# TensorE's program for attention heads 1 to 6, written out instead of looped

## The chip, the core and the metric

The kernel runs on one core of a Trainium2 chip. The core has five engines that run programs of their own and meet at semaphores: TensorE (PE: matmuls and weight loads), VectorE (DVE), ScalarE (ACT), GpSimd (POOL) and SyncE (SP, which here issues the DMAs). The metric is the device time of one execution in microseconds, as the median of several runs.

## The reference

The input is 2048 rows `x` of 256 values and a sparse matrix `adj` of 2048 x 2048. Two parts are added to `x`: graph attention with 8 heads, whose logits get `adj` as a bias and as a mask, and a layer of two experts picked out of eight for the whole set of rows.

```python
q = (x @ Wq).reshape(h, n, d); k = ...; v = ...
a = einsum('hnd,hmd->hnm', q, k) * scale + adj + adj
a = where(adj == 0, -1000000.0, a)
a = where(adj == 0, 0.0, softmax(a))
x = x + (einsum('hnm,hmd->hnd', a, v) reshaped to n rows) @ Wout
...
x = x + sum over the two picked experts of weight * (gelu(x @ w1 + b1) @ w2 + b2)
```

The rows are layer-normalised ahead of each part. `reshape(h, n, d)` without a transpose means that head h works on rows 256 h to 256 h + 255 of `x`, each of which yields eight positions.

## The kernel before, in words

**Numbers.** Every 32-bit operand is split into two 16-bit parts, `hi` and `lo`, and a product is three matmuls (hi x hi, hi x lo, lo x hi; the function `three`, L463 to L465). ACT makes `hi` by a copy, DVE makes `lo` by subtraction. So a matrix that PE has left in PSUM passes through ACT (`copy_proj`, L677), then DVE (`split_proj`, L860), before PE can take it as an operand.

**One head of PE** (`head`, L570). It runs `scores(h, 0)`: 24 matmuls into PSUM banks 0 to 3. Then `values_out` (L500): sixteen groups of 12 matmuls in the order `VO_ORDER`, which begins v0, v1, v2, ("o",0), v3, ("o",1). A "v" group projects the values of one column of the head, an "o" group multiplies such a projection by the output weights. Each group has its bank by `VO_BANKS` (4, 5, 0, 1, 2, 3, ...), and waits for the bank's former content: a group on bank 0 or 1 for the first half of the score reduction (`logits_ready`, L508), an "o" group besides for the split of its "v" group (`proj_split`, L517). After `scores(h, 1)` come fourteen steps of `scores(h, t)` and `weigh(h, t - 2)`; `weigh` (L549) multiplies the transposed probabilities by `vo`, 32 matmuls (L560, L562). At the end stand the keys and queries of the next head (`keys_queries`) and `weigh` of the last two tiles, so that a head's last matmul is one of L562 and the next head's first is one of L463, a score.

**The other engines.** DVE reduces each half of a score tile with the bias and a running maximum (`bias_half`, L874, then the negated maximum, L880), splits projections (L860), makes `p_lo` (L893), and adds the weighed rows (`add_rows`, L907 and L911), which is also the last that it does in a head. ACT copies projections (L677), exponentiates (L682, released by the negated maximum), copies `p_hi` (L697) and the second half of each weighed tile (`copy_out`, L704). SP reloads the bias tiles from memory (L330, released by the negated maximum) and transposes the probabilities by DMA (L341, L346). POOL has one small power operation a head.

**Loops.** Head 0 and head 7 are written out on every engine, as they carry the start and the end of neighbouring stages. Heads 1 to 6 are a hardware loop on every engine (`pe.Fori`, `act.Fori`, `dve.Fori`, `sp.Fori`, all from 1 to H - 1, six turns, so five jumps back; POOL loops from 2 to H). In the loop the head's number is a register: wait thresholds such as `h * PJ + PJ` and the slice of the output weights (L525) are computed from it. The experts' part has a loop of its own on PE (`pe.Fori(1, NQ - 1)`, two turns of `quarter`), far shorter in code than a head.

Of the kernel before, what the change touches and what calls it, by code (L numbers as in the profile page):

```python
# [26 lines left out]
def graph_attention_moe(nc, x, adj, wq, wk, wv, wout, gate_w, gate_b, w1, b1, w2, b2, out, bias_dram):  # L27
    N, D = x.shape
    H = wq.shape[1] // D
    E, _, F = w1.shape  # L30
    TOP = 2
    DC = D // P
# [11 lines left out]
    with ExitStack() as ctx:  # L44
# [267 lines left out]
        def _(sp):  # L312
# [36 lines left out]
            for i in range(NW):  # L349
                src, st, _, _ = piece(i)  # L350
                sp.dma_start(st, src).then_inc(piece_loaded(i)[0], 16)
                if i == 7:
                    for t in range(2):
                        load_adj(t)
# [10 lines left out]
            for t in range(NT):  # L365
                if t >= NT - 2:
                    if t == NT - 2:
                        for k in range(2):
                            sp.wait_ge(bias_stored[k], 8 * NT)
                    load_bias(t, t + 2 - NT)  # L370
                move_probs(t, t)
                if t + 2 < NT:
                    store_bias(t + 2)
                if t + 4 < NT:
                    load_adj(t + 4)
                if 1 <= t <= NL:
                    i = NW + t - 1
                    if t > 1:
                        sp.wait_ge(wo_split, t)
                    src, st, _, _ = piece(i)  # L380
                    sp.dma_start(st, src).then_inc(wo_loaded, 16)
# [79 lines left out]
        def _(pe):  # L461
# [108 lines left out]
            def head(h, first, last):  # L570
                scores(h, 0)
                values_out(h, first)
                scores(h, 1)
                for t in range(2, NT):
                    scores(h, t)
                    weigh(h, t - 2)
                    if t == 8 and not last:
                        transpose_rows(XT_BANK, x_norm, 2 * h + 4)
                if last:
                    pe.wait_ge(logits_ready, 2 * H * NT)  # L580
                    for g in range(6):
                        x2_group(g)
                else:
                    keys_queries(h + 1, False)
                weigh(h, NT - 2)
                weigh(h, NT - 1)
# [2 lines left out]
            transpose_rows(XT_BANK, x_norm, 2)  # L589
            keys_queries(0, True)  # L590
            head(0, True, False)
            with pe.Fori(1, H - 1) as h:
                head(h, False, False)
            head(H - 1, False, True)

# [509 lines left out]
```

## Time and profile before

| what | us |
|---|---|
| median of 3 runs | 1981.36 |
| lowest and highest | 1981.05, 1981.86 |
| profiled execution, own time | 1981.59 |
| its span, first to last instruction | 1979.8 |
| PE busy | 1873.4 |
| DVE busy | 1208.0 |
| ACT busy | 788.8 |

A row of the timeline gives the start in us from the span's start, the duration, the engine, the line, the operation, the tile written and the tile read, the shape and how many instructions stand in the row. In brackets stands the idle time of the engine ahead of it and what ended it; "issue" is a wait for nothing that the profile shows. Matmuls overlap, and their ends are modelled: in an unbroken sequence one starts before the modelled end of the one before, so starts are the safer measure. A row of the DMA view gives a queue, its kind, its packets, the megabytes and the share of the time of 16 DMA engines; the queues named "instruction" bring program code to the engines.

### The profile page before, as it was taken

How to read it: one execution, taken by the hardware profiler on the slowest of the kernel's cores; microseconds unless marked ns; L12 is line 12 of the kernel's file. 1: busy time of each engine (PE TensorE's matmuls, PEld its weight loads, DVE VectorE, ACT ScalarE, POOL GpSimd, SP SyncE). 2: the span in 40 equal slices, each digit the busy share in tenths (PEclk: the TensorE clock that was granted, in tenths of full speed). 3: DMA queues.
4: the chain of work that ended last, by engine and by line, in shares of the span. 5: the costliest groups of instructions: out<-in, count | busy, mean ns of one | idle time of the engine just before them, and what ended most of it. 6: DMA issues, size and time to landing. Idle time of an engine off the chain costs nothing.

```text
span 1979.8 us, 32205 instructions
## 1 busy us (share of the span) xinstructions
PE 1873.4 (95%) x11473; PEld 1130.1 (57%) x11473; DVE 1208.0 (61%) x2102; ACT 788.8 (40%) x1014; POOL 135.9 (7%) x80
## 2 busy tenths in 40 slices
PE   6877799999999999999999999999999999887999
PEld 4533357555755566556655675557555764444666
DVE  6777974665466546665566546654665466667544
ACT  4423244444344435444444434443344343343322
POOL 2243320000000000000000000000000001113000
PEclk9988999999999999999999999999999999998999
DMA  8469881898279836985399719982798367752000
GB/s 284 129 187 244 236 211 44 204 209 205 55 170 212 200 81 148 214 197 128 86 222 205 176 45 214 211 202 57 172 211 204 78 144 171 171 131 88 12 11 22
DMA packets 578084, 306.33 MB, mean 155 GB/s; under 512 B 544116, under 2 KB 556422, under 8 KB 559494
## 3 DMA queue, kind: packets, MB, share of 16 engines
q1 hardware_dynamic: 577926, 304.18, 63.8%
q8 instruction: 104, 1.70, 0.3%
q14 instruction: 54, 0.44, 0.1%
HBM read 151.01 MB, written 18.87 MB: 86 GB/s over the span
## 4 chain that ended last, share of the span: by engine, by line
PE 78%; DVE 10%; issue 8%; ACT 2%; DMA 1%; SPq 1%; DVEq 0%; POOL 0%; ACTq 0%
PE psum L560 17%; PE psum L463 17%; PE psum L464 17%; PE psum L465 17%; PE psum L562 9%; DVE p_lo L893 3%; DVE logits L874 3%; ACT p_hi L697 1%; DMA adj_raw<-in_adj 1%; DVE bias L927 1%; DVE rows L911 1%; DVE out_sum L907 0%; SPq L341 0%; DVE stats L811 0%; ACT logits L682 0%
## 5 line engine op out<-in xcount | busy, mean ns | idle before, releaser
L560 PE MATMUL psum<-vo,pT 128*128 128x512 f16 x2048 | 678.6, 382 | 22.2 <-DMA pT<-p_lo 22.2
L893 DVE TENSOR_TENSOR p_lo<-logits,p_hi 128x1024 f16<-128x1024 f32 x256 | 344.2, 1380 | 369.2 <-ACT p_hi L697 344.5
L562 PE MATMUL psum<-vo,pT 128*128 128x256 f16 x2048 | 561.3, 274 | 0.0
L682 ACT ACTIVATE logits<-logits,negmax 128x2048 f32<-128x2048 f32 x128 | 256.2, 2002 | 721.1 <-DVE negmax L880 721.1
L463 PE MATMUL psum<-k_mem,q_mem 128*128 128x512 f16 x1024 | 392.0, 383 | 49.4 <-DVE max_a L874 19.2
L464 PE MATMUL psum<-k_mem,q_mem 128*128 128x512 f16 x1024 | 391.9, 383 | 0.0
L465 PE MATMUL psum<-k_mem,q_mem 128*128 128x512 f16 x1024 | 391.5, 382 | 0.0
L560 PEld LDWEIGHTS psum<-vo,pT 128*128 128x128 f16 x2048 | 201.5, 98 | 267.8 <-issue 30.0
L697 ACT ACTIVATE p_hi<-logits 128x1024 f16<-128x1024 f32 x256 | 257.3, 1049 | 47.3 <-ACT logits L682 22.1
L562 PEld LDWEIGHTS psum<-vo,pT 128*128 128x128 f16 x2048 | 201.4, 98 | 35.7
L463 PE MATMUL psum<-xT_hi,w_parts 128*128 128x256 f16 x768 | 211.1, 275 | 6.3 <-issue 4.9
L464 PE MATMUL psum<-xT_lo,w_parts 128*128 128x256 f16 x768 | 211.1, 275 | 0.0
L465 PE MATMUL psum<-xT_hi,w_parts 128*128 128x256 f16 x768 | 210.9, 275 | 0.0
L463 PEld LDWEIGHTS psum<-k_mem,q_mem 128*128 128x128 f16 x1024 | 100.8, 98 | 178.1 <-issue 63.8
L874 DVE CUSTOM_DVE_ANT_0 logits<-psum,bias 128x1024 f32<-128x1024 f32 x128 | 156.7, 1224 | 53.1 <-PE psum L465 25.4
L874 DVE CUSTOM_DVE_ANT_0 logits<-psum,bias,max_a 128x1024 f32<-128x1024 f32 x128 | 164.0, 1281 | 29.9 <-PE psum L465 27.3
L465 PEld LDWEIGHTS psum<-k_mem,q_mem 128*128 128x128 f16 x1024 | 101.0, 99 | 123.5 <-issue 4.6
L464 PEld LDWEIGHTS psum<-k_mem,q_mem 128*128 128x128 f16 x1024 | 100.9, 98 | 108.6 <-issue 3.8
L433 POOL TENSOR_TENSOR ln_r<-ln_v,minus_half 128x1 f32<-128x1 f32 (+1 forms) x24 | 14.4, 599 | 1376.6 <-DVE ln_v L819 1376.5
L437 POOL TENSOR_TENSOR bias<-bias,adj_raw 128x2048 f32<-128x2048 f32 x16 | 92.9, 5803 | 169.6 <-DVE bias L927 169.6
L907 DVE TENSOR_TENSOR out_sum<-psum,out_lo 128x256 f32<-128x256 f32 x128 | 53.8, 420 | 60.5 <-ACT out_lo L704 60.5
L778 ACT ACTIVATE adj_raw<-psum,b1T 128x512 f32<-128x512 f32 x64 | 44.0, 687 | 117.1 <-PE psum L465 116.1
(120 smaller groups left out, 1847.5 us busy)
## 6 DMA issues: line engine op xcount, KB each, us to landing
bias<-bias_tiles SPq DMA_DIRECT2D x112, 1024.0 KB, 4.8
adj_raw<-in_adj SPq DMA_DIRECT2D x16, 1024.0 KB, 7.6
bias_tiles<-bias SPq DMA_DIRECT2D x16, 1024.0 KB, 5.2
pT<-p_hi SPq DMA_TRANSPOSE x256, 3.4
pT<-p_lo SPq DMA_TRANSPOSE x256, 3.2
x_raw<-in_x SPq DMA_DIRECT2D x8, 256.0 KB, 2.7
rows<-in_x SPq DMA_DIRECT2D x2, 1024.0 KB, 15.2
logits<-in_L_ffn_w SPq DMA_DIRECT2D x8, 256.0 KB, 3.5
```

Source lines behind the costliest of these rows:

```text
L437: nc.gpsimd.tensor_tensor(by_position(bias[:, t % 2]), by_position(bias[:, t % 2]), by_column(adj_raw[:, t % 2]), ALU.add).then_inc(bias_m ...
L463: nc.tensor.matmul(o, a_hi, b_hi, start=first, stop=False)
L464: nc.tensor.matmul(o, a_hi, b_lo, start=False, stop=False)
L465: return nc.tensor.matmul(o, a_lo, b_hi, start=False, stop=last)
L560: nc.tensor.matmul(o, pT[:, slot, 0, b], vo[:, b].rearrange("p a d -> p (a d)"), start=(b == 0), stop=False)
L562: mm = nc.tensor.matmul(o[:, D:2 * D], pT[:, slot, 1, b], vo[:, b, 0], start=False, stop=(b == NT - 1))
L682: nc.scalar.activation(logits[:, par], logits[:, par], ACT.Exp, bias=negmax[:, par:par + 1], scale=1.0, accum_out=rowsum[:, par:par + 1]). ...
L697: nc.scalar.activation(p_hi[:, cols], logits[:, t % 2, cols], ACT.Copy).then_inc(p_hi_ready, 1)
L778: nc.scalar.activation(hid[:, n % 2], bank(n % 2), ACT.Gelu, bias=b1T[:, n:n + 1], scale=1.0 / W_SCALE).then_inc(gelu_ready, 1)
L874: nc.vector.tensor_tensor_reduce(logits[:, par, cols], psum[:, 2 * half:2 * half + 2].rearrange("p b n -> p (b n)"), bias[:, par, cols], 2 ...
L893: nc.vector.tensor_tensor(p_lo[:, cols], logits[:, t % 2, cols], p_hi[:, cols], ALU.subtract).then_inc(p_lo_ready, 1)
L907: nc.vector.tensor_tensor(out_sum[:], bank(OUT0 + par)[:, 0:D], out_lo[:, par], ALU.add).then_inc(sums_made, 1)
```

## The change

PE's loop over heads 1 to 6 becomes a Python loop: the program is emitted six times, and the head's number is a constant in each. The matmuls and their order, operands and waits are the same. The loops of ACT, DVE, SP and POOL stay.

```diff
             keys_queries(0, True)
             head(0, True, False)
-            with pe.Fori(1, H - 1) as h:
+            for h in range(1, H - 1):
                 head(h, False, False)
             head(H - 1, False, True)
```

## Rows read from the trace of the kernel before

**Rows 1.** The page, busy time of each engine: us, share of span, instructions

```profile
PE 1873.4 (95%) x11473; PEld 1130.1 (57%) x11473; DVE 1208.0 (61%) x2102; ACT 788.8 (40%) x1014; POOL 135.9 (7%) x80
```

**Rows 2.** Waits, PE, 320 to 1580 us: waiter, releaser, us in total, times, longest

```profile
PE psum L463 <- issue: 4.5, 5, 1.1
```

**Rows 3.** Timeline, PE, the boundary from head 1 to head 2

```profile
525.01 0.27 PE L562 MATMUL psum<-vo,pT 128*128 128x256 f16 x1
526.42 0.38 PE L463 MATMUL psum<-k_mem,q_mem 128*128 128x512 f16 x1 [1.14 <-issue]
```

**Rows 4.** Timeline, PE, first score matmul of heads 3, 4, 5 and 6

```profile
735.67 0.38 PE L463 MATMUL psum<-k_mem,q_mem 128*128 128x512 f16 x1 [0.65 <-issue]
...
945.25 0.38 PE L463 MATMUL psum<-k_mem,q_mem 128*128 128x512 f16 x1 [0.98 <-issue]
...
1154.90 0.38 PE L463 MATMUL psum<-k_mem,q_mem 128*128 128x512 f16 x1 [1.06 <-issue]
...
1364.14 0.38 PE L463 MATMUL psum<-k_mem,q_mem 128*128 128x512 f16 x1 [0.65 <-issue]
```

**Rows 5.** Timeline, PE, boundary from head 0 to 1, first score of head 7

```profile
316.58 0.27 PE L562 MATMUL psum<-vo,pT 128*128 128x256 f16 x1
316.69 0.38 PE L463 MATMUL psum<-k_mem,q_mem 128*128 128x512 f16 x1
...
1572.58 0.38 PE L463 MATMUL psum<-k_mem,q_mem 128*128 128x512 f16 x1
```

**Rows 6.** DMA view: 942 to 947 us; 526 to 532 us; 314.6 to 323.5 us

```profile
q8 instruction: 2, 0.03, 2.9%
...
q14 instruction: 3, 0.02, 1.7%
...
DMA  0000000000000000000000000000000000000000
```

**Rows 7.** Timeline, PE, the jump back of the loop in the experts' part

```profile
1893.27 0.27 PE L465 MATMUL psum<-w_parts,pT 128*128 128x256 f16 x1
1893.38 0.38 PE L463 MATMUL psum<-q_mem,w_parts 128*128 x1
```

**Rows 8.** Timeline, DVE, the boundary from head 1 to head 2

```profile
526.60 0.48 DVE L911 SCALAR_TENSOR_TENSOR rows<-out_sum,rinv,rows 128x256 f32<-128x256 f32 x1 [0.19 <-DVE out_sum L907]
531.05 1.22 DVE L874 CUSTOM_DVE_ANT_0 logits<-psum,bias 128x1024 f32<-128x1024 f32 x1 [3.96 <-issue]
...
533.89 0.69 DVE L860 SCALAR_TENSOR_TENSOR vT_lo<-psum,vT_hi 128x512 f16<-128x512 f32 x1
```

**Rows 9.** Timeline, DVE, first score reduction of heads 3, 4, 5 and 6

```profile
740.63 1.22 DVE L874 CUSTOM_DVE_ANT_0 logits<-psum,bias 128x1024 f32<-128x1024 f32 x1 [3.82 <-issue]
...
949.88 1.22 DVE L874 CUSTOM_DVE_ANT_0 logits<-psum,bias 128x1024 f32<-128x1024 f32 x1 [3.81 <-issue]
...
1159.45 1.23 DVE L874 CUSTOM_DVE_ANT_0 logits<-psum,bias 128x1024 f32<-128x1024 f32 x1 [3.81 <-issue]
...
1369.40 1.22 DVE L874 CUSTOM_DVE_ANT_0 logits<-psum,bias 128x1024 f32<-128x1024 f32 x1 [4.11 <-issue]
```

**Rows 10.** Timeline, PE, first matmul of ("o",0) in heads 1 and 2

```profile
325.80 0.27 PE L463 MATMUL psum<-wo_hi,vT_hi 128*128 x1
...
535.53 0.27 PE L463 MATMUL psum<-wo_hi,vT_hi 128*128 x1
```

**Rows 11.** Timeline, DVE and PE around 41 us: PE waits for a split

```profile
40.53 1.27 DVE L860 SCALAR_TENSOR_TENSOR q_mem<-psum,q_mem 128x512 f16<-128x512 f32 x2
...
41.94 0.59 PE L463 MATMUL psum<-k_mem,q_mem 128*128 128x512 f16 x1 [8.44 <-DVE q_mem L860]
```

**Rows 12.** Timeline, ACT, copy of v0 in head 2

```profile
533.11 0.60 ACT L677 ACTIVATE vT_hi<-psum 128x512 f16<-128x512 f32 x1 [7.29 <-PE psum L465]
```

**Rows 13.** Windows, boundary from head 1 to 2: busy us by engine, PEclk, DMA

```profile
523.50:526.50 3.00, 1.86 (x13) 0.99 (x11) 0.42 (x1) 0.38 (x1) 0.00 (x0) 1.00 0.00 0
```

**Rows 14.** DMA view, 1572.6 to 1779 us, head 7

```profile
q8 instruction: 8, 0.13, 0.3%
```

## The prediction

> **What bounds the kernel now.** I read the engines' busy times first: TensorE (PE) is busy 95% of the span, VectorE (DVE) 61% [rows 1]. So the question is what ends PE's few waits in the stretch that the edit touches. I then asked for the waits from 320 to 1580 us, where heads 1 to 6 run. PE has one entry there: 5 waits before the first score matmul, "issue", 4.5 us in all [rows 2]. No engine and no transfer makes PE wait inside these heads, so only those five can be won.
>
> Then the timelines at the head boundaries. Ending head 1, the last weigh matmul starts at 525.01 and the first score matmul of head 2 at 526.42 [rows 3]; four more boundaries show the same idle stretch [rows 4]. These are the five places where PE jumps back. Into head 1 (fall into the loop) the two starts are 0.11 apart, and into head 7 (fall out of it) no idle is noted [rows 5]. Straight code crosses a boundary without a gap.
>
> Next the DMA view around these places. In 5 us around the turn from 3 to 4, two packets of the queue q8 (instructions) move, and in 6 us behind the turn from 1 to 2 three packets of q14, the other instruction queue [rows 6]; around the straight entry into head 1 nothing moves for 9 us [rows 6]. So the turns go with fetches of program. The loop of PE in the expert part is the contrast: at its turn the two matmuls start 0.11 us apart [rows 7].
>
> Last, DVE at the same turns. It keeps its loop, and it shows a longer gap than PE: from the end of the last row update (526.60 + 0.48) to the first score reduction at 531.05 it idles 3.96 us on "issue" [rows 8]; the other four are 3.82, 3.81, 3.81 and 4.11 [rows 9].
>
> **The change part by part.**
>
> *PE's five jumps go.* The gap is the noted idle plus 0.16, since modelled ends overlap: 525.01 to 526.42 is 1.41 against the straight 0.11, so 1.30 where 1.14 is noted [rows 3, 5]. With the same 0.16 the others are 0.81, 1.14, 1.22 and 0.81 [rows 4]. Sum 5.28 us, all on the path. The page "Advanced Engine Details and Errata" of the Trainium skill (Control Flow Timing) gives about 108 ns for a compare-and-branch; by it five turns would give back 0.54 us and the time would be 1980.8. The trace disagrees at these turns, by 0.81 to 1.30. The page "Runtime: NRT & Kernel Launch" of the Trainium skill (Instruction fetch mechanics) says that a taken branch to a target outside the fetched window waits for a DMA of it; by it PE alone would gain the whole gap. The q8 packets agree.
>
> *Registers and wait values.* Wait thresholds and the output-weight slice become constants. Inside heads 1 to 6 PE waits for nothing [rows 2], so register work there lies beside matmuls: zero.
>
> *What is late next.* PE's head starts with 24 score matmuls, then v0, v1, v2 and ("o",0) of the value order. ("o",0) waits for DVE's split of v0 (L517, L860). In straight running its first matmul starts 9.11 after the first score: 316.69 to 325.80; at the turn 526.42 to 535.53, also 9.11 [rows 3, 5, 10], so it doesn't wait today. After the change it would start 0.11 + 9.11 = 9.22 after the last weigh matmul.
>
> DVE's time doesn't move with it. Its last row update hangs on the last weigh, its turn on its own jump. From the start of the last weigh matmul to the first reduction it is 531.05 - 525.01 = 6.04, then 5.88, 5.88, 5.88 and 6.18 (the weigh start is PE's row less its idle and 0.27) [rows 3, 4, 8, 9]. From there the two reductions, the negation and the v0 split run back to back and end at 533.89 + 0.69, that is 3.53 later [rows 8]. PE starts about 0.13 after such a split: 40.53 + 1.27 = 41.80 against 41.94 [rows 11]. So ("o",0) may start at 9.70, 9.54, 9.54, 9.54 and 9.84: waits of 0.48, 0.32, 0.32, 0.32 and 0.62, sum 2.06. **Net 5.28 - 2.06 = 3.2 us.**
>
> *Other covers.* v2 needs the first reduction. In straight running it starts one group of 12 matmuls ahead of ("o",0), 12 x 0.11 = 1.3 earlier, so 7.9 after the last weigh; the reduction ends at 6.04 + 1.22 and is seen by about 7.4, at the worst turn by 7.6: no wait. ScalarE's copy of v0 ends at 533.71 today [rows 12], ahead of the split at 533.89 [rows 8]; even unmoved it costs nothing. Its exponential and SP's next bias load wait for DVE's negation and so move back by as much as PE's new wait, not more; later waits of the value order had no stall and shift together. POOL's power step is off the path. In head 7 PE waits for DVE, but DVE starts there from PE's scores, so what is won arrives at the end.
>
> *Clock.* The granted clock is 1.00 (2.4 GHz) across a present gap [rows 13]; shorter waits leave it there: zero.
>
> *Program.* The same instructions are streamed from memory. Head 7, straight, takes 8 packets of q8 [rows 14]. No row shows six such heads in a line, so bounds: nothing, or a block that comes late like those at the turns. I take nothing, since heads 0 and 7 are straight too and PE's waits within head 7 name DVE and DMA only.
>
> *The uncertain term* is DVE's turn. From below: if it shrinks by 0.3 to 0.6 because PE no longer fetches beside it, no wait remains and the gain is 5.28. From above: if all five are like the last (6.18), the waits are 3.1 and the gain 2.2. I take the turns as measured, as three of five agree within 0.01.
>
> The profiled execution took 1981.59 (span 1979.8), the median is 1981.36, 0.23 less; against the profiled one the sum gives 1978.4, against the median **1978.1**, a gain of 0.16%. A measurement of this kernel tells about 0.2%, 4.0 us, from no change.
>
> **The rivals.**
> 1. *The whole gap is won.* DVE's turn shortens by about 0.5 us without PE's blocks on the way, so ("o",0) finds its operand. For: q8 and q14 packets fall into the same few microseconds [rows 6]. Against: both engines' turns vary independently (PE 0.81 at the shortest and at the longest of DVE's). Time 1981.4 - 5.3 = 1976.1. Over 4.0 us needs waits below 1.3 in sum, 0.15 less for each turn.
> 2. *Little is won.* Another thing fills the boundary: only the jump itself goes. The expert loop's turn, 0.11 as in straight code [rows 7], would price a jump at almost zero: 1981.3. Or DVE's turns come out at their longest, 6.18 and more: 1979.2 and above. Against: the straight boundaries have no gap [rows 5]. The rule of 108 ns belongs here.
> 3. *The straight stream starves: slower.* Each new block of PE's program must arrive in time, some 8 a head [rows 14], 48 in six heads; one that is late costs what a turn does, 5.28 / 5 = 1.06. With three late ones the gain is gone, with seven the time is over 0.2% up. If two per head are late: 12 x 1.06 - 3.2 = 9.5, so 1990.9. For: the transposes of the probabilities load the DMA engines in the same heads. Against: heads 0 and 7 show no such wait, nor do the loop's own bodies [rows 2].
>
> **How the numbers follow.** Forecast (gain 2.2 to 4.0) 0.57; rival 1 (4.0 to 5.6) 0.24; rival 2 (0 to 2.2) 0.11; rival 3 0.08. Faster by over 0.2% is rival 1: 0.24. Within 0.2% are the forecast and rival 2: 0.68. Slower: 0.08. The forecast's own range is 1977.4 to 1979.2. The range to hold 8 in 10 takes in rival 1 and the near part of rival 2: 1975.8 to 1980.0.
>
> **What would show it.** Right: no "issue" wait of PE at the five boundaries, first scores 0.11 after the last weigh; five new waits of PE before the output-weight matmuls, released by DVE's L860, 0.2 to 0.5 us each as noted; DVE's first reduction still 5.9 to 6.2 after the last weigh; q8 without its pair at a boundary. Wrong: no such wait and DVE's turn shorter (rival 1); an idle stretch before the first score that stays (rival 2); "issue" waits of PE scattered inside the heads (rival 3); or a wait of PE that moves to a later group of the value order.

## The result and the profile after

The changed kernel takes 1977.94 us (median of 22 runs, 1976.97 to 1979.21), the one before 1981.06 beside it (22 runs). The ratio is 0.9983, 95% interval 0.9977 to 0.9989: 0.17% faster. 1978.1 was forecast, from 1981.36; the gain is 3.1 to 3.4 us by either base, against 3.2.

The busy times and the two instruction queues on the page after; the first line answers to [rows 1]:

```profile
PE 1873.5 (95%) x11473; PEld 1130.0 (57%) x11473; DVE 1208.0 (61%) x2102; ACT 789.2 (40%) x1014; POOL 135.8 (7%) x80
...
q8 instruction: 91, 1.49, 0.3%
q14 instruction: 54, 0.44, 0.1%
```

The work that these lines count is the same to the instruction on PE and DVE; what has gone is waits, and register and branch instructions, which they leave out (in all 31814 instructions against 32205). The boundary from head 1 to head 2 in PE's timeline, answering to [rows 3], and behind it the first matmul of ("o",0) with the one ahead of it, answering to [rows 10]:

```profile
524.83 0.27 PE L562 MATMUL psum<-vo,pT 128*128 128x256 f16 x1
...
524.94 0.38 PE L463 MATMUL psum<-k_mem,q_mem 128*128 128x512 f16 x1
...
533.94 0.27 PE L465 MATMUL psum<-xT_hi,w_parts 128*128 128x256 f16 x1
534.52 0.27 PE L463 MATMUL psum<-wo_hi,vT_hi 128*128 128x256 f16 x1 [0.31 <-issue]
```

The gap of 1.30 is gone: 0.11 from start to start. In its place ("o",0) starts 9.58 after the first score instead of 9.11, so it is 0.47 late. DVE at the same boundary, answering to [rows 8]:

```profile
526.41 0.48 DVE L911 SCALAR_TENSOR_TENSOR rows<-out_sum,rinv,rows 128x256 f32<-128x256 f32 x1 [0.19 <-DVE out_sum L907]
530.88 1.23 DVE L874 CUSTOM_DVE_ANT_0 logits<-psum,bias 128x1024 f32<-128x1024 f32 x1 [3.99 <-PE psum L465]
...
533.72 1.29 DVE L860 SCALAR_TENSOR_TENSOR vT_lo<-psum,vT_hi 128x512 f16<-128x512 f32 x2
```

Two readings. The idle 3.99 us ahead of the reduction are now put down to PE's L465, as that is the semaphore it would wait for; but the first half of the scores was complete at about 524.94 + 2.59 = 527.5, some 3.3 us before. The engine named had long been done; what DVE waits for is its own program. And the split row holds two instructions (x2): the first, of v0, takes 0.69 [rows 8] and so ends at 533.72 + 0.69 = 534.41, and PE starts 0.11 later. PE's wait is noted as "issue", so the name doesn't show the releaser; the times do.

PE's waits from 320 to 1580 us, answering to [rows 2]:

```profile
PE psum L463 <- issue: 0.7, 2, 0.4
```

That list holds only two of the five, as three stay below what it notes. By starts, that is by how much more than the straight 9.11 lies between the first score and ("o",0), it is late by 0.47, 0.30, 0.30, 0.52 and 0.29, sum 1.88 us.

To place a difference, four times are enough: the last weigh matmul of head 0, the same of head 6, and the span's end. Worked out from PE's timeline and the spans, for all the kernels whose runs are told below:

| kernel | heads 1 to 6 | over 1250.62 | from there to the end |
|---|---|---|---|
| before | 1255.89 | 5.27 | 407.33 |
| changed | 1252.48 | 1.86 | 407.33 |
| DVE written out too (e1) | 1250.62 | 0 | 407.72 |
| DVE alone written out (e2) | 1255.72 | 5.10 | 408.13 |
| ACT and SP too, DVE looped (e3) | 1252.63 | 2.01 | 407.28 |
| PE, DVE, ACT, SP written out (e4) | 1250.62 | 0 | 408.21 |
| PE in pairs, DVE looped (e5) | 1254.67 | 4.05 | 407.42 |
| PE in pairs, DVE written out (e6) | 1252.89 | 2.27 | 408.05 |
| e1 with short loops (e7) | 1250.62 | 0 | 408.07 |

1250.62 is the length of six heads without any boundary loss: three kernels have it to the hundredth. Before, 5.27 stood over it, the five gaps; after, 1.86, the five late starts. By starts the change so gives 3.41 us; the 3.12 between the medians lie within their interval, 2.2 to 4.6 us.

### The profile page after: what moved, and what is told of

Its sections match the earlier page's. It is cut to its first block, busy times and chain, and to the rows that moved or that the text cites. A ratio compares the mean times of both kernels' runs of the same rounds, so it can differ in the third digit from the quotient of the medians.

```text
span 1976.2 us, 31814 instructions
## 1 busy us (share of the span) xinstructions
PE 1873.5 (95%) x11473; PEld 1130.0 (57%) x11473; DVE 1208.0 (61%) x2102; ACT 789.2 (40%) x1014; POOL 135.8 (7%) x80
## 3 DMA queue, kind: packets, MB, share of 16 engines
q8 instruction: 91, 1.49, 0.3%
## 4 chain that ended last, share of the span: by engine, by line
PE 78%; DVE 10%; issue 8%; ACT 2%; SPq 1%; DMA 1%; DVEq 0%; POOL 0%; ACTq 0%
PE psum L560 17%; PE psum L463 17%; PE psum L464 17%; PE psum L465 17%; PE psum L562 9%; DVE p_lo L893 3%; DVE logits L874 2%; ACT p_hi L697 1%; DMA adj_raw<-in_adj 1%; SPq L341 1%; DVE bias L927 1%; DVE rows L911 1%; DVE out_sum L907 0%; DVE stats L811 0%; SPq L346 0%
## 5 line engine op out<-in xcount | busy, mean ns | idle before, releaser
L463 PE MATMUL psum<-k_mem,q_mem 128*128 128x512 f16 x1024 | 392.0, 383 | 44.8 <-DVE max_a L874 19.1
L465 PE MATMUL psum<-k_mem,q_mem 128*128 128x512 f16 x1024 | 391.6, 382 | 0.0
L463 PE MATMUL psum<-xT_hi,w_parts 128*128 128x256 f16 x768 | 211.0, 275 | 6.3 <-issue 4.9
L465 PE MATMUL psum<-xT_hi,w_parts 128*128 128x256 f16 x768 | 210.9, 275 | 0.0
L463 PEld LDWEIGHTS psum<-k_mem,q_mem 128*128 128x128 f16 x1024 | 100.8, 98 | 172.3 <-issue 57.1
L465 PEld LDWEIGHTS psum<-k_mem,q_mem 128*128 128x128 f16 x1024 | 100.9, 99 | 123.3 <-issue 4.6
```

The costliest lines, as they stand in the source:

```text
L463: nc.tensor.matmul(o, a_hi, b_hi, start=first, stop=False)
L465: return nc.tensor.matmul(o, a_lo, b_hi, start=False, stop=last)
```

## The experiments

The kernels of e1 to e4 ran together, and so did e5 to e7; the ratio is always against the kernel before in the same runs. The intervals reach about 0.1%, or 2 us, to either side, so a smaller difference between two of these kernels is read from the starts in one profiled execution of each and is not shown by their times.

**e1, DVE's heads written out as well.**

```diff
-            with dve.Fori(1, H - 1) as h:
+            for h in range(1, H - 1):
                 head(h, False, False)
```

> VectorE's heads 1 to 6 are written out as well. Theory (what is left at the five boundaries is VectorE's own jump back): no wait before (o,0), the first score reduction 3.0 us after the first score instead of 5.8 to 6.0; the five waits of the changed kernel (starts late by 0.47, 0.30, 0.30, 0.52, 0.29, sum 1.9 us) go, so 1.9 us below the changed kernel, 5.2 below the one before: about 1976.0. Rival (the waits come from ScalarE's or SP's jump, or from TensorE's own stream): they stay, 1977.9.

Measured: 1975.82 us, ratio 0.9975 (0.9965 to 0.9985). DVE and PE at the boundary from head 1 to head 2:

```profile
526.09 0.48 DVE L911 SCALAR_TENSOR_TENSOR rows<-out_sum,rinv,rows 128x256 f32<-128x256 f32 x1 [0.19 <-DVE out_sum L907]
527.58 1.22 DVE L874 CUSTOM_DVE_ANT_0 logits<-psum,bias 128x1024 f32<-128x1024 f32 x1 [1.01 <-PE psum L465]
...
524.61 0.38 PE L463 MATMUL psum<-k_mem,q_mem 128*128 128x512 f16 x1
...
533.72 0.27 PE L463 MATMUL psum<-wo_hi,vT_hi 128*128 128x256 f16 x1
```

The reduction comes 2.97 after the first score, and ("o",0) at 533.72 - 524.61 = 9.11 with no wait. All 1.86 us over the straight length have gone with DVE's jumps, so these were the cause of what the change left behind. The time is clearly below that of the kernel before; its interval overlaps the changed kernel's.

**e2, DVE's heads alone.** The same edit in the kernel before, PE's loop kept.

> TensorE keeps its loop, VectorE's heads 1 to 6 are written out. Theory (in the kernel before, VectorE's jump is covered by TensorE's own): TensorE's five gaps stay at 0.8 to 1.3 us, sum 5.3; time as before, 1981.1, within 0.4. Rival (the two fetches hinder one another): the gaps shrink, for instance by half, 1978.5.

Measured: 1981.92 us, ratio 1.0003 (0.9994 to 1.0012). PE's waits from 320 to 1575 us:

```profile
PE psum L463 <- issue: 4.3, 5, 1.1
```

PE's five gaps stay (0.96, 1.05, 1.25, 0.95, 0.89 by starts, 5.1 in sum). So the engine whose gap is the longer one gives nothing alone, as PE's own gap covers it; and the fetches of the two don't hinder each other by more than the spread of the gaps.

**e3, ACT's and SP's heads as well, DVE's loop kept.**

```diff
-            with sp.Fori(1, H - 1) as h:
+            for h in range(1, H - 1):
...
-            with act.Fori(1, H - 1) as h:
+            for h in range(1, H - 1):
```

> ScalarE's and SP's heads 1 to 6 are written out as well, VectorE keeps its loop. Theory: no change against the changed kernel, 1977.9, waits before (o,0) of 0.3 to 0.5 us stay. Rival (ScalarE's jump delays v0's copy, or the bias load comes late): 1.9 us less, 1976.0.

Measured: 1977.24 us, ratio 0.9981 (0.9972 to 0.9990), 2.01 over the straight length against 1.86. ACT's and SP's loops cost nothing on the path.

**e4, all four engines.** The edits of e1 and e3 together.

> Heads 1 to 6 are written out on TensorE, VectorE, ScalarE and SP. Theory: the same as with TensorE and VectorE alone, 1976.0. Rival (more program to be streamed costs something): above that, towards 1978.

Measured: 1976.36 us, ratio 0.9978 (0.9969 to 0.9987). The six heads are at their straight length. No starving of the longer programs shows there; the end of the kernel is told under e6.

**e5, PE's loop in pairs.**

```diff
-            with pe.Fori(1, H - 1) as h:
-                head(h, False, False)
+            with pe.Fori(0, (H - 2) // 2) as pair:
+                head(pair * 2 + 1, False, False)
+                head(pair * 2 + 2, False, False)
```

> TensorE's loop has three turns of two heads, so two jumps back (after heads 2 and 4); VectorE keeps its loop of six turns. Theory (each jump costs a fetch of its own, 0.8 to 1.3 us, and each straight boundary a wait of 0.3 to 0.5 for VectorE): two gaps of about 1.06 and three waits of about 0.4, sum 3.3, against 5.3 before and 1.9 in the changed kernel: 1979.3. Rival (the loss is not by jump but by boundary or by code length): 1981 or 1978.

Measured: 1980.1 us, ratio 0.9992 (0.9983 to 1.0002). PE's waits from 320 to 1575 us (lines from L592 on are one lower here):

```profile
PE psum L463 <- issue: 1.9, 2, 1.0
PE psum L463 <- DVE vT_lo L861: 1.3, 3, 0.6
```

Here the trace itself names both kinds: two jumps, two gaps; three straight boundaries, three waits for DVE's split (L860 in the other kernels). By starts they are 1.09 and 1.16, and 0.73, 0.51 and 0.57: 4.06 against 3.3 expected. The kinds and counts were right; the waits for DVE were 0.6 each, not 0.4. The trace shows where the 0.2 lie: here ("o",0) starts 0.30 behind the end of the split, in the changed kernel 0.10. The head's number is a register again, and between the wait and the first weight load PE's sequencer has a register operation (FUSED_REGOPS, L463, 60 ns) that the changed kernel doesn't have. In time the kernel can't be told from the one before, as the interval holds 1.

**e6, pairs, and DVE written out.** The edits of e5 and e1.

> TensorE's loop has three turns of two heads, VectorE's heads are written out. Theory: two gaps of about 1.06 alone, 2.1 us in all: 3.2 below the kernel before, 1977.9. Rival (the gap grows with the length of the body, or shrinks without VectorE's fetch beside it): outside 1977.3 to 1978.5.

Measured: 1979.17 us, ratio 0.9989 (0.9980 to 0.9998); 0.7 us outside the expected band, which the interval alone would allow. The profile lists two waits, 2.0 us:

```profile
PE psum L463 <- issue: 2.0, 2, 1.1
```

By starts the gaps are 1.07 and 1.21, and the three boundaries without a jump have none, so the heads hold what the theory says (2.27 over the straight length, 3.0 below the kernel before). Part of what is missing lies elsewhere: behind head 6 this kernel takes 408.05. The table shows that as a pattern: with DVE looped the part behind head 6 takes 407.28 to 407.42 in four kernels, with DVE written out 407.72 to 408.21 in five. So writing out DVE's heads gives back 0.3 to 0.9 us in code that it doesn't touch. One place of it stands in the traces. In the layer norm of head 7, from the start of L814 to that of L819 (L815 and L820 in e5 and e6), DVE takes 0.33 in the four kernels with its loop, and 0.68 in e1, e2, e4 and e6; a packet of q14 starts within 1.6 us behind that wait, and none in the looped kernels. In e7, whose DVE program has a few instructions more, L814 to L819 is back at 0.33, and an idle 0.41 on "issue" stands ahead of a score reduction of head 7 instead, again with a packet of q14 behind it. That fits program blocks which end at other instructions once DVE's program is longer, but no run was made to show it. The rest, behind the last matmul (3.5 to 3.6 us with DVE looped, 3.5 to 4.1 with it written out), stays open.

**e7, short loops.** In e1's kernel, at the ends of heads 1 to 5, a loop of two turns on PE and on DVE.

```diff
                 head(h, False, False)
+                if h < H - 2:
+                    with pe.Fori(0, 2):
+                        own_wait(pe)
```

> TensorE's and VectorE's heads are written out, and at the ends of heads 1 to 5 both get a loop of two turns that only adds to a semaphore nobody waits for: five jumps back on each engine whose target lies a few instructions behind. Theory (a jump costs only when its target's block of program must be fetched): no gap at the boundaries, time as with both written out, 1976.0, within 0.4. Rival (jumping itself drains the engine): gaps of 0.8 us or more come back on TensorE and 3.8 us on VectorE, 1978 to 1981.

Measured: 1976.16 us, ratio 0.9973 (0.9964 to 0.9983): nothing lost, the heads at 1250.62. So jumping as such doesn't leave the gaps of 0.8 us or more. It doesn't show that a near jump is free: by the prices that e8 to e10 give, two turns take about 1.0 us on PE, under a lead of 2.8, and 0.7 on DVE, under the 1.01 that it idles there for PE in e1.

**e8, e9 and e10, many short turns.** The same loop with 64 and with 128 turns on PE alone, and with 32 turns on DVE alone, one run each.

> As with TensorE and VectorE written out, with a loop of 64 turns on TensorE at the end of heads 1 to 5 (each turn adds to a semaphore that nobody waits for). Measures the price of a jump within code that is already there, and how far TensorE's queue runs ahead. Theory (such a jump is a small part of a microsecond): a gap of 64 times that price less the queue's lead, some microseconds a boundary or nothing. Rival (a jump costs 0.8 us or more wherever it goes): over 46 us at each boundary.

> The same with 128 turns. The gap's growth over that with 64 turns, divided by 64, is the price of one turn, and 64 such turns less the gap at 64 turns is the lead that covers it. Theory: price under 0.3 us, lead between 1 and 10 us, so that the jump back over a whole head, which shows 1.06 us, took that lead and 1.06 us more. Rival: 0.8 us a turn or more.

> As with TensorE and VectorE written out, with a loop of 32 turns on VectorE alone at the end of heads 1 to 5. Theory (the 3.8 us of VectorE's jump over a head are a fetch, a short jump is a small part of a microsecond): the first score reduction comes later than 3.0 us after the first score by under 32 x 0.3 = 9.6 us. Rival (VectorE's jump costs 3.8 us wherever it goes): by over 100 us.

Measured: 2140.11, 2307.46 and 2020.53 us. PE's waits inside the six heads with 64 turns, then with 128:

```profile
PE psum L463 <- issue: 151.8, 5, 30.4
```

```profile
PE psum L463 <- issue: 318.5, 5, 63.7
```

By starts the gaps are 30.53 and 63.86 on average. A turn so costs (63.86 - 30.53) / 64 = 0.52 us, and 64 x 0.52 - 30.53 = 2.8 us of each loop don't appear: PE's matmuls still in the queue cover them. The price of a turn is above the 0.3 expected; the lead is in its bounds. The totals hold more than the gaps: PE stands idle, its granted clock then falls from 1.00 to 0.50 (1.2 GHz; in e8 from 527.9 to 558.6 us), and the matmuls that follow at first run at that level, so that ("o",0) in e8 is late by another 10.9 us over the five heads. DVE with 32 turns:

```profile
526.19 0.48 DVE L911 SCALAR_TENSOR_TENSOR rows<-out_sum,rinv,rows 128x256 f32<-128x256 f32 x1 [0.19 <-DVE out_sum L907]
537.87 1.23 DVE L874 CUSTOM_DVE_ANT_0 logits<-psum,bias 128x1024 f32<-128x1024 f32 x1 [11.20 <-issue]
```

The loop's 32 branch records at this boundary start from 526.5 to 537.6, so a turn takes 11.1 / 31 = 0.36 us, a tenth of the 3.8 to 4.1 that the jump over a head takes [rows 8, 9]. The first reduction comes 13.16 after the first score, 10.2 later than in e1 and beyond the 9.6 expected, as the turn was put at under 0.3. "3.8 us wherever it goes" falls all the same.

The trace also records the loops' own register operations by line. First the loop over heads in the kernel before, then the short loop in e8's, then the loop of pairs in e5 and DVE's loop in the kernel before (minimum, median and longest in ns):

```profile
L592 PEldq ALU_OP  x6: 32/32/32, 522.2 to 1569.7; - x6
L592 PEldq COMPARE_BRANCH  x6: 79/3486/3777, 522.3 to 1569.8; - x6
```

```profile
L595 PEldq ALU_OP  x320: 36/36/42, 522.1 to 1519.3; - x160
L595 PEldq COMPARE_BRANCH  x320: 76/208/232, 522.2 to 1519.4; - x160
```

```profile
L592 PEldq COMPARE_BRANCH  x3: 76/3605/3670, 731.6 to 1568.7; - x3
...
L1001 DVEq COMPARE_BRANCH  x6: 60/68/68, 527.1 to 1574.5; - x6
```

Six branches end the six turns of PE's loop. The one that isn't taken took 79 ns; the five taken ones took 3.78, 3.30, 3.63, 3.75 and 3.34 us, in the order of the gaps 1.30, 0.81, 1.14, 1.22 and 0.81, and each gap is 2.5 less than its branch. The short loop's longest is 232 ns. Same engine, same instruction: what differs is how far back the target lies, and twice the distance (e5) costs no more. The first of the six begins at 522.3, 2.7 us before the last weigh matmul starts at 525.01 [rows 3], about the lead that e8 and e9 give. On DVE the record itself is short, 60 to 68 ns, and the price stands in the idle time behind it.

The packets point to what the far branch waits for. In the kernels before, e2, e5 and e6 PE takes 14 such branches. In each of them one packet of q8 starts, 0.9 to 1.4 us after the branch does, takes 0.9 to 1.4 us, and the branch ends 1.3 to 1.5 us behind the packet. On DVE two packets of q14 follow each far branch, and the first reduction starts 2.0 to 2.1 us behind the second (15 turns of the kernels before, changed and e5). So the length of a turn goes with its fetch.

## Why the prediction was right, and the step that missed

**The gap.** 5.28 us were put on PE's five jumps; six heads of the kernel before are 5.27 us longer than straight ones. The whole of it went. What the jump is was argued from packets of program on q8 [rows 6] and the short loop's 0.11 [rows 7]; the branch rows and e7 to e9 now show that a near jump takes some 0.2 us and the far one 3.3 to 3.8. That it waits for the fetch of its target is read from the packets, whose landing the branch's end follows in 14 of 14 turns; no run varied the fetch on purpose.

**The price of a jump.** 108 ns for a compare-and-branch, from "Advanced Engine Details and Errata" of the Trainium skill (Control Flow Timing), is of the size of the near branches here, 76 to 232 ns on PE. The far one, 3.3 to 3.8 us, is some thirty times that. It is described by the rule on taken branches outside the fetched window in "Runtime: NRT & Kernel Launch" (Instruction fetch mechanics, the Trainium skill); the trace agrees with that rule on both engines, with a packet inside each far branch of PE and two in the 3.8 to 4.1 us that DVE idles.

**What is late next.** The wait was expected ahead of ("o",0), released by DVE's split of v0, as 0.48, 0.32, 0.32, 0.32 and 0.62; it came there as 0.47, 0.30, 0.30, 0.52 and 0.29, 1.88 against 2.06. The first reduction was expected 6.04, 5.88, 5.88, 5.88 and 6.18 after the last weigh and came at 6.05, 5.89, 5.88, 6.11 and 5.87: DVE's turn is the same size, and which turn is the longer one varies from run to run, with its packets. e1 shows that DVE's loop is the cause, e3 that ACT's and SP's are not.

**Registers and clock.** Both were put at zero. The straight length of 1250.62 holds in kernels with constants, and looped PE reaches it but for its gaps (1255.72 - 5.10 = 1250.62 in e2; in e6 the boundaries without a jump have no gap although the head's number is a register). Where PE does wait, register work isn't free: it is the 0.2 us a wait of e5, which constants spare the changed kernel. The granted clock across the boundary and across the new wait is 1.00 in the changed kernel, as in [rows 13]; the windows view:

```profile
523.50:526.50 3.00, 3.00 (x18) 1.61 (x17) 0.51 (x2) 0.38 (x1) 0.00 (x0) 1.00 0.00 0
533.00:536.00 3.00, 2.69 (x26) 2.20 (x24) 1.98 (x5) 2.73 (x4) 0.00 (x0) 1.00 0.34 68
```

**Program.** "The same instructions are streamed from memory" was the step that missed, though it cost nothing. The page has 13 packets of q8 fewer, 91 against 104 before, 1.49 MB against 1.70, and e5 with its two jumps has 96: each jump back costs two to three packets more than straight code. q8 changes with PE's loop alone (104 in e2 too, 91 in e1, e3 and e4). The packets of q14 that the prediction named at the turns go with DVE's loop: written out, it takes that queue from 54 to 36 (e1, e2), and the changed kernel keeps 54. Rival 3's 48 blocks in six heads were 63 in the changed kernel and 76 in the loop. From 5 us ahead of the last weigh to 4 us behind it q8 has one packet or none at the five boundaries, where before it had three, as expected. Rival 3, starving, has no sign in the heads of the kernels that are straight on PE: three of them run at 1250.62, and the other two are over it by their late ("o",0) alone.

**The rivals.** Rival 1 (the whole gap) needed DVE's turn to shrink when PE no longer fetches beside it; it didn't shrink, and e2 has PE's gaps unchanged without DVE's. It takes e1, the removal of DVE's loop, to get there. Rival 2 (little) fell with the gap.

## What to carry to other kernels

A hardware loop whose body is long costs at its jump back: here 3.3 to 3.8 us on PE, of which all but 0.8 to 1.3 lay under queued matmuls, and 3.8 to 4.1 of idle time on DVE, while the loops of ACT and SP cost nothing on the path (e3). Removing one engine's jump only wins up to the next engine's, so set each engine's restart against the first point where another one waits for it, in times from one common event, before writing the code out. Look at the compare-and-branch rows of the loop's line first: on PE they gave the price, on DVE the idle time behind them did. A near jump is cheap, not free: 0.52 us a turn on PE and 0.36 on DVE here, which two turns could hide and 64 or 32 could not.

## What was not expected of the hardware

Straight code moved less program than the loop (1.49 MB against 1.70). A taken branch of PE took about 208 ns where the target is near and 3304 to 3777 where it is a head away, and it ended 1.3 to 1.5 us behind one packet of q8 each time. And the part of the kernel behind head 6 grew by 0.3 to 0.9 us wherever DVE's earlier heads were written out; in four of the five kernels 0.35 of it is one wait of DVE, and the cause stays open.
